# Attention scores from one product with Wq Wk^T, and expert slots with part of the choice made ahead

## The edit

The scores need only `(x Wq + bq)(x Wk + bk)^T`, which is `x (Wq Wk^T) x^T` with terms of the biases. Wq Wk^T is now formed on the chip at the start from a transposed copy of the weights, each group has one product with it (2 chunks in place of the 4 of q and k), and the raw normalised rows, copied by ScalarE to `xn_t`, take the place of q. A term that depends on the key's token is carried as an extra column of v (258 columns in place of 256), and VectorE adds it while it masks the scores. The v product of a tile now fills a bank of its own, so 4 tiles take turns in two banks, and `take_v` empties them one by one. In the slots the two best experts of 28 of the 32 tiles are chosen at the end of the stage before, the gates are computed on GpSimd, `expert` and `order` come after the indices, half of the low weights and b2 are loaded once the gates are out, and ScalarE calls Gelu once ahead of the experts.

```diff
+    FIRST_CHOSEN = TILES - GT
+
+    def wide(c4, a, b):
+        return c4[:, a:b].unsqueeze(2).to_broadcast([P, b - a, EXPERTS])
+
+    def choose(dve, steps, room, a, b, s_mx=None, s_hot=None, s_m2=None):
+
+        l = logit[:, a:b, :]
+        c = room[:, 0:TILES * EXPERTS].rearrange("p (t e) -> p t e", t=TILES)[:, a:b, :]
+        rank = room[:, TILES * EXPERTS:TILES * (EXPERTS + 2)].rearrange("p (k t) -> p k t", k=2)
+        rank_e = const("rank_e").unsqueeze(1).to_broadcast([P, b - a, EXPERTS])
+
+        def done(ins, told, n):
+            if told:
+                ins.then_inc(told, 1)
+                dve.wait_ge(told, n)
+            else:
+                steps.chain(ins)
+
+        steps.chain(dve.tensor_reduce(best[:, 0, a:b], l, AX.X, ALU.max))
+        done(dve.tensor_tensor(l, l, wide(best[:, 0, :], a, b), ALU.subtract), s_mx, 1)
+        steps.chain(dve.scalar_tensor_tensor(c, l, 0.0, rank_e, ALU.is_equal, ALU.mult))
+        steps.chain(dve.tensor_reduce(rank[:, 0, a:b], c, AX.X, ALU.max))
+        done(dve.tensor_tensor(hot[:, 0, a:b, :], c, wide(rank[:, 0, :], a, b), ALU.is_equal), s_hot, 1)
+        steps.chain(dve.scalar_tensor_tensor(c, hot[:, 0, a:b, :], TAKEN, l, ALU.mult, ALU.add))
+        done(dve.tensor_reduce(best[:, 1, a:b], c, AX.X, ALU.max), s_m2, 1)
+        steps.chain(dve.tensor_tensor(c, c, wide(best[:, 1, :], a, b), ALU.is_equal))
+        steps.chain(dve.tensor_tensor(c, c, rank_e, ALU.mult))
+        steps.chain(dve.tensor_reduce(rank[:, 1, a:b], c, AX.X, ALU.max))
+        done(dve.tensor_tensor(hot[:, 1, a:b, :], c, wide(rank[:, 1, :], a, b), ALU.is_equal), s_hot, 2)
...
-                sp.dma_start(w_sb[:, :, :], w_qkv.rearrange("(c p) n -> p c n", p=P)).then_inc(s_w, 16)
+                sp.dma_start(wqk_t[:, :, :], w_qk_t.rearrange("(c p) n -> p c n", p=P)).then_inc(s_w, 16)
+                sp.dma_start(wv_sb[:, :, 0:D], w_qkv[:, 2 * D:3 * D].rearrange("(c p) n -> p c n", p=P)).then_inc(s_wv, 16)
...
-                def take_q_k(g):
+                def take_k(g):
 
                     if g >= 2:
                         act.wait_ge(s_s, GT * (g - 1))
-                    for m in range(2 * KC):
-                        act.wait_ge(s_qk, 2 * KC * g + m + 1)
-                        to = q_t[:, g % 2, m, :] if m < KC else k_t[:, g % 3, m - KC, :]
-                        act.activation(to, bank[2 + m % 2][:, :], ACT.Identity, bias=bqk[:, m:m + 1]).then_inc(s_qks, 1)
+                    for m in range(KC):
+                        act.wait_ge(s_qk, KC * g + m + 1)
+                        act.activation(k_t[:, g % 3, m, :], bank[2 + m][:, :], ACT.Identity, bias=c_sb[:, m:m + 1]).then_inc(s_qks, 1)
+
+                def keep_rows(g):
+
+                    if g >= 3:
+                        act.wait_ge(s_s, GT * (g - 2))
+                    for k in range(KC):
+                        act.wait_ge(s_xlo, KC * g + k + 1)
+                        act.activation(xn_t[:, g % 3, k, :], bank[2 + k][:, :], ACT.Copy).then_inc(s_xt32, 1)
...
-                act.wait_ge(s_w, 16)
-                act.activation(w_hi[:, :, 0:2 * D], w_sb[:, :, 0:2 * D], ACT.Copy).then_inc(s_whi, 1)
-                act.activation(w_hi[:, :, 2 * D:3 * D], w_sb[:, :, 2 * D:3 * D], ACT.Copy).then_inc(s_whi, 1)
+                act.wait_ge(s_alg, 1)
+                act.activation(wa_hi[:, :, :], bank[0][:, :].rearrange("p (c n) -> p c n", c=KC), ACT.Copy).then_inc(s_whi, 1)
+                act.wait_ge(s_wv, 16)
+                act.wait_ge(s_ext, 6)
+                act.activation(wv_hi[:, :, :], wv_sb[:, :, :], ACT.Copy).then_inc(s_whi, 1)
                 copy_rows(0)
-                act.wait_ge(s_b, 16 * 6)
+                keep_rows(0)
+                act.wait_ge(s_b, 16 * 5)
                 for g in range(G):
-                    take_q_k(g)
+                    take_k(g)
                     if g >= 3:
...
                     round_weights(g, 0)
+                    if g < G - 1:
+                        keep_rows(g + 1)
...
                         dve.wait_ge(s_o, GT * (g - 1))
-                    for h in range(2):
-                        dve.wait_ge(s_v, 2 * g + h + 1)
-                        dve.tensor_tensor(v_sb[:, g % 3, 2 * h:2 * h + 2, :], bank[4 + h][:, :].rearrange("p (t n) -> p t n", t=2),
-                                          bv_sb[:, :].unsqueeze(1).to_broadcast([P, 2, D]), ALU.add).then_inc(s_vs, 1)
+                    for t in range(GT):
+                        dve.wait_ge(s_v, GT * g + t + 1)
+                        dve.tensor_tensor(v_sb[:, g % 3, t, :], bank[4 + t % 2][:, 0:VE], bv_sb[:, :], ALU.add).then_inc(s_vs, 1)
...
                     dve.wait_ge(s_s, GT * g + t + 1)
-                    if t:
-                        at = CONST_COLS["mask_own"][0]
-                        dve.tensor_tensor(sc[:, t % 2, 0:P + SPAN], bank[t % 2][:, 0:P + SPAN],
-                                          cst[:, at:at + P + SPAN], ALU.mult).then_inc(s_ss, 2)
-                        return
-                    dve.tensor_tensor(sc[:, t % 2, 0:P], bank[t % 2][:, 0:P], const("mask_own"),
-                                      ALU.mult).then_inc(s_ss, 1)
-                    at = CONST_COLS["mask_first"][0] + g * SPAN
-                    dve.tensor_tensor(sc[:, t % 2, P:P + SPAN], bank[t % 2][:, P:P + SPAN],
-                                      cst[:, at:at + SPAN], ALU.mult).then_inc(s_ss, 1)
+                    if t == 0:
+                        dve.wait_ge(s_vs, GT * (g + 1))
+                    at = CONST_COLS["mask_prev"][0] if t else CONST_COLS["mask_first"][0] + g * SPAN
+                    pb, tb = (g % 3, t - 1) if t else ((g - 1) % 3, GT - 1)
+                    dve.scalar_tensor_tensor(sc[:, t % 2, 0:P], bank[t % 2][:, 0:P], v_sb[:, g % 3, t, D:D + 1], const("mask_own"),
+                                             ALU.add, ALU.mult).then_inc(s_ss, 1)
+                    dve.scalar_tensor_tensor(sc[:, t % 2, P:P + SPAN], bank[t % 2][:, P:P + SPAN], v_sb[:, pb, tb, D:D + 1],
+                                             cst[:, at:at + SPAN], ALU.add, ALU.mult).then_inc(s_ss, 1)
...
+                dve.wait_ge(s_alg, 2)
+                dve.tensor_copy(c_sb[:, :], bank[1][:, 0:KC]).then_inc(s_ext, 1)
+                for k in range(KC):
+                    dve.tensor_copy(wv_sb[:, k, D:D + 1], bank[1][:, KC + k:KC + k + 1]).then_inc(s_ext, 1)
+                dve.tensor_copy(bv_sb[:, D:D + 1], bank[1][:, 2 * KC:2 * KC + 1]).then_inc(s_ext, 1)
                 dve.wait_ge(s_whi, 1)
-                dve.tensor_tensor(w_lo[:, :, 0:2 * D], w_sb[:, :, 0:2 * D], w_hi[:, :, 0:2 * D].bitcast(F32), ALU.subtract).then_inc(s_wlo, 1)
+                dve.tensor_tensor(wa_lo[:, :, :], bank[0][:, :].rearrange("p (c n) -> p c n", c=KC), wa_hi[:, :, :].bitcast(F32), ALU.subtract).then_inc(s_wlo, 1)
                 left(0)
                 dve.wait_ge(s_whi, 2)
-                dve.tensor_tensor(w_lo[:, :, 2 * D:3 * D], w_sb[:, :, 2 * D:3 * D], w_hi[:, :, 2 * D:3 * D].bitcast(F32), ALU.subtract).then_inc(s_wlo, 1)
...
                 last_turned()
+                dve.wait_ge(s_lgs, G - 1)
+                choose(dve, steps, rows[:, 0, :, :].rearrange("p t n -> p (t n)"), 0, FIRST_CHOSEN)
                 keep_logits(G - 1)
...
-                    for m in range(2 * KC):
-                        if m >= 2:
-                            pe.wait_ge(s_qks, 2 * KC * g + m - 1)
+                    pe.wait_ge(s_xt32, KC * (g + 1))
+                    for m in range(KC):
                         cols = slice(m * P, (m + 1) * P)
-                        multiply(pe, bank[2 + m % 2][:, :], lambda k: w_hi[:, k, cols], lambda k: w_lo[:, k, cols],
+                        multiply(pe, bank[2 + m][:, :], lambda k: wa_hi[:, k, cols], lambda k: wa_lo[:, k, cols],
                                  lambda k: xn_hi[:, k, :], lambda k: xn_lo[:, k, :], KC, nothing, s_qk)
                     if g == 0:
                         pe.wait_ge(s_wlo, 2)
-                    for h in range(2):
-                        if g >= 1:
-                            pe.wait_ge(s_vs, 2 * g + h - 1)
-                        for t in (2 * h, 2 * h + 1):
-                            rows_t = slice(t * P, (t + 1) * P)
-                            multiply(pe, bank[4 + h][:, (t % 2) * D:(t % 2 + 1) * D],
-                                     lambda k: xn_hi[:, k, rows_t], lambda k: xn_lo[:, k, rows_t],
-                                     lambda k: w_hi[:, k, 2 * D:3 * D], lambda k: w_lo[:, k, 2 * D:3 * D], KC, nothing,
-                                     s_v if t % 2 else None)
+                    for t in range(GT):
+                        if GT * g + t >= 2:
+                            pe.wait_ge(s_vs, GT * g + t - 1)
+                        rows_t = slice(t * P, (t + 1) * P)
+                        multiply(pe, bank[4 + t % 2][:, 0:VE], lambda k: xn_hi[:, k, rows_t], lambda k: xn_lo[:, k, rows_t],
```

(54 more changed lines are left out.)

## What the kernel has to compute

```python
def _L0_attn_a_ref(x, W_qkv, b_qkv, ln_w, ln_b):      # x: [2, 2048, 256]
    q, k, v = jnp.split(x @ W_qkv + b_qkv, 3, axis=-1)
    scores = jnp.einsum('bid,bjd->bij', q, k) / scale
    scores = scores * _band_mask(T, 64, x.dtype)[None, :, :]   # no softmax
    out = jnp.einsum('bij,bjd->bid', scores, v)
    return _layer_norm(out, ln_w, ln_b)

def _L0_ffn_ref(x, Wg, bg, W1, b1, W2, b2):           # 8 experts, the 2 best per token
    probs = jax.nn.softmax((x @ Wg + bg) / 5.0, axis=-1)
    vals, idx = jax.lax.top_k(probs, 2)
    gates = mask_of(idx, vals) / (vals.sum() + 1e-9)
    h = gelu(x @ W1[e] + b1[e]); out = h @ W2[e] + b2[e]
    return sum over e of gates[e] * out[e]
```

## Baseline

| | |
|---|---|
| measured time, median of 3 | 976.86 us (976.23 to 979.25) |
| profiled execution, its own time | 972.14 us |
| span in the trace | 970.4 us |
| mean granted clock of TensorE | 0.932 |
| attention, 30 to 140 us of the span | TensorE busy 110.0 of 110 us, VectorE 68.9, ScalarE 56.4, GpSimd 80.3 |
| tail of the attention, first slots and start of the experts, 155 to 215 us | TensorE busy 31.3 of 60 us, VectorE 42.2 |

### Profiler output for the unedited kernel

How to read it: one execution, slowest core, us unless ns; L and a number is a source line. 1 busy time by engine, 2 the same in 40 slices (tenths; PEclk the granted TensorE clock), 3 DMA queues, 4 the chain that set the end, 5 groups by cost and what they waited for, 6 DMA issues and landing times. The chain is left out here.

```text
span 970.4 us, 19874 instructions
## 1 busy us (share of the span) xinstructions
PE 850.3 (88%) x5560; PEld 762.1 (79%) x5560; DVE 567.2 (58%) x1436; ACT 437.8 (45%) x875; POOL 529.9 (55%) x364
## 2 busy tenths in 40 slices
PE   5999998549999999999169998996289999999994
PEld 4899997438999999999147778996279999999993
DVE  6676655665555555555156665773845555555552
ACT  2455553325555555555123332444245555555552
POOL 3488674025787777786212230110057787777863
PEclk9999999569999999999669999996689999999997
DMA  9655456753444444444351004433734544444442
GB/s 308 236 175 174 152 191 225 288 194 64 75 79 79 79 78 79 75 82 60 56 162 42 1 1 187 139 105 137 263 73 73 84 78 78 71 79 77 79 70 35
DMA packets 80770, 111.11 MB, mean 115 GB/s; under 512 B 15200, under 2 KB 67040, under 8 KB 80160
## 3 DMA queue, kind: packets, MB, share of 16 engines
q0 software_dynamic: 27264, 37.82, 24.1%
q1 hardware_dynamic: 42528, 69.93, 20.5%
q10 hardware_dynamic: 10880, 2.11, 1.2%
HBM read 62.62 MB, written 47.22 MB: 113 GB/s over the span
## 5 line engine op out<-in xcount | busy, mean ns | idle before, releaser
L1117 POOL DMA_INDIRECT m_xg<-row_table,m_idx x142 | 157.0, 1106 | 128.0 <-POOLq L896 76.3
L1225 DVE TENSOR_TENSOR m_ht_lo<-m_ht,m_ht_hi 128x512 fp32r<-128x512 f32 x142 | 98.4, 693 | 147.0 <-ACT m_ht L1175 147.0
L1174 ACT ACTIVATE m_ht_hi<-bank 128x512 fp32r<-128x512 f32 x142 | 85.0, 599 | 207.2 <-PE bank L1276 207.2
L1124 POOL DMA_INDIRECT out_x<-m_y_sc,m_idx x71 | 116.8, 1645 | 41.6 <-SPq L1147 22.6
L1124 POOL DMA_INDIRECT sum<-m_y_sc,m_idx x71 | 114.4, 1611 | 41.6 <-SPq L1147 20.7
L247 PE MATMUL bank<-w_hi,m_xt_hi 128*128 x284 | 102.4, 442 | 1.1 <-ACT m_xt_hi L1161 1.1
L247 PE MATMUL bank<-w_hi,m_ht_hi 128*128 x568 | 101.9, 301 | 1.5 <-ACT m_ht_hi L1174 1.5
L1209 DVE TENSOR_TENSOR m_h<-bank,m_b 128x512 f32<-128x512 f32 x142 | 97.0, 683 | 5.6 <-PE bank L252 5.5
L1219 DVE TENSOR_TENSOR m_y<-bank,m_b 128x256 f32<-128x256 f32 x142 | 60.3, 424 | 58.9 <-PE bank L252 57.5
L252 PE MATMUL bank<-w_hi,m_ht_lo 128*128 x568 | 90.5, 281 | 0.0
L252 PE MATMUL bank<-w_hi,m_xt_lo 128*128 x284 | 90.2, 399 | 0.0
(11 more groups left out here) (199 smaller groups left out, 1624.3 us busy)
## 6 DMA issues: line engine op xcount, KB each, us to landing
a_stage<-in_w SPq DMA_DIRECT2D x16, 512.0 KB, 4.2
w_low<-a_stage SPq DMA_DIRECT2D x16, 512.0 KB, 2.9
m_w_lo<-w_low SPq DMA_DIRECT2D x4, 2048.0 KB, 15.1
w_lo<-w_low SPq DMA_DIRECT2D x2, 2560.0 KB, 10.1
a_x_sb<-in_x SPq DMA_DIRECT2D x8, 512.0 KB, 9.4
sum<-a_x_sb SPq DMA_DIRECT2D x8, 512.0 KB, 2.9
row_table<-a_rows_sb SPq DMA_DIRECT2D x8, 512.0 KB, 3.7
m_b<-in_b SPq DMA_DIRECT2D x2, 2048.0 KB, 7.5
```

What stands on the lines that cost most here:

```text
L1117: pool.indirect_dma_start(xg[s % RING][:, :], None, table, bass.IndirectOffsetOnAxis(idx[:, s:s + 1], 0)).then_inc(s_g[s % RING], 16)
L1124: pool.indirect_dma_start(total, bass.IndirectOffsetOnAxis(idx[:, s:s + 1], 0), y_sc[s % RING][:, :], None, compute_op=ALU.add).then_inc(s ...
L1174: act.activation(ht_hi[:, :, :], in_bank, ACT.Gelu).then_inc(f_ghi, 1)
L1225: dve.tensor_tensor(ht_lo[:, :, :], ht[:, :, :], ht_hi[:, :, :].bitcast(F32), ALU.subtract).then_inc(f_glo, 1)
```

## Expected

TensorE, busy without a gap, was taken to bound the attention groups and a VectorE chain the slots. Attention +2, slots -9.8 and choice +0.6 sum to about -7 us: 976.86 to 969.5, range 955 to 979 us.

## Measured

The edit cost 0.99% of the run time.

The changed kernel takes 986.83 us (median of 8) against 976.64 of the kernel before: ratio 1.0099, 95% interval 1.0082 to 1.0116. In a second comparison the ratio is 1.0077 (1.006 to 1.0094). It is slower by about 0.9%, where 0.7% faster was forecast. (The 976.86 us ahead of the prediction is the median of the first three of the eight.) The profiled execution took 986.89 us with a span of 985.1.

The account below looks back on a forecast made before the run.

Parts of the forecast that it names:

- the gain of the shorter products turns into a wait: Attention groups: halving the q and k products removes 2.8 us a group, 22 us at most; most becomes waiting for v banks.
- such a wait costs no more than its length: Attention from the third group: tile 2 starts near 107.0 against 106.58, perhaps 0.4 us a group lost, +2 us.
- way to slower: Attention: v waits 2 us a group beyond what is removed, or TensorE's clock falls with gaps; 984 us; slower 0.12.
- the third and fourth groups lose 0.4 us at most: Attention: from the third group on nothing gained, perhaps 0.4 us a group lost, as VectorE's round starts from TensorE's logits.
- The first two groups: Start of the attention: without output rows on VectorE these groups gain 2 us each, -4 us.
- the start: Ahead of the first turn: forming Wq Wk^T costs some 4 us.
- the slots: Chain on VectorE in the slots stages: 4.9 us shorter, twice, -9.8 us.
- The smaller choice: Slots, VectorE: eleven operations shrink from 0.42 to about 0.19 us, -2.5 us a stage.
- the gates on GpSimd: Slots: three operations leave VectorE for GpSimd, 0.45 us each with the gap, -1.4 us a stage.
- Putting `expert` and `order` behind the indices: Slots: three operations leave the way to the indices, -0.7 us a stage.
- The early Gelu: ScalarE's Gelu called ahead of the experts: saves some 0.3 us a stage.
- The choice on 28 tiles: Stage before the slots: some 4.3 us of work nearly fits in VectorE's 3.73 us idle time, +0.6 us.

## Review

### Why the prediction was wrong

The forecast was 969.5 us, 0.7% faster, within 955 to 979; the kernel takes 986.83, ratio 1.0099 (1.0082 to 1.0116).

**Main cause.** From the third group of the attention on TensorE waits in each until VectorE has emptied a bank of v, and runs at half clock for some microseconds behind that wait. The products of q and k became one, 2.8 us a group shorter, but tile 2's v product now shares a bank with tile 0's, and VectorE comes to the eviction (its copy out of the bank) only behind the output rows. In a late group of the changed kernel TensorE is idle for 2.79 us, the granted clock in the 4 us behind it is 0.58 against 1.00 before, and the eight turns (transposes) of the next rows take 1.91 us against 1.03. The period is 21.0 us against 18.9. With the eviction of two tiles moved ahead in VectorE's order and nothing else, the period is 17.3 us, the turns take 1.04, the granted clock from 60 to 150 us is 1.00 against 0.89, and the kernel takes 965.73 us, ratio 0.9903 (0.987 to 0.9936).

**Right: the gain of the shorter products turns into a wait.** The prediction said that the products of q and k save 2.8 us a group, that VectorE's round holds tile 2 back, and that tile 2 would start 0.4 us later than before. In the fifth and sixth groups it starts 7.24 us into the group against 7.00, so 0.24 later; in the seventh 6.34, where VectorE was earlier. The same change of banks put alone into the kernel before gives 7.41 and 7.24 us in the fifth and sixth, with a ratio of 1.0034 (1.0011 to 1.0057). There VectorE's place in the order sets this moment, whether TensorE's products ahead of it are long or short.

**Wrong, the failed step: that such a wait costs no more than its length.** The sum took a late group as 0.4 us longer. TensorE used to be busy right up to tile 2; now it stands still first, and then works at 1.2 GHz in place of 2.4. From tile 2 to the next group takes 13.79 us against 11.92, which is 1.87 us for the same work, over four times the loss assumed; 1.62 of it has arisen by the first scores, and the rest is not attributed. Over the third to the seventh group these stretches grew by 1.70, 2.65, 1.87, 1.82 and 1.86 us, together 9.9, where the sum had nothing. The prediction named a falling clock only as its way to slower, with 984 us. The Trainium skill, page "TensorE: Matmul & The Clock Gate", part 1 (The HAM clock gate), says that the engine's default state is the slow one and that activity releases it. The traces agree for these gaps of 1.8 to 4.0 us (1.91 against 1.03 us for the same turns).

**Wrong: that the third and fourth groups lose 0.4 us at most.** Their periods grew from 16.26 to 18.71 and from 19.01 to 23.14 us. The gaps ahead of tile 2 are 3.33 and 4.00 us there. VectorE's round was taken to start with TensorE's logits, but these groups have none to wait for, and it trails by itself. Timelines of both engines in the fourth group, of the changed kernel and then of the kernel before:

```profile
68.64 0.82 PE L233 MATMUL bank<-a_xn_hi,a_wa_hi 128*128 128x512 f32 x2
...
76.73 0.75 DVE L569 TENSOR_TENSOR v_sb<-bank,bv_sb 128x258 f32<-128x258 f32 x2
77.20 0.80 PE L233 MATMUL bank<-a_wv_hi,a_xn_hi 128*128 128x258 f32 x2 [4.00 <-DVE v_sb L569]
```

```profile
61.66 0.81 PE L247 MATMUL bank<-a_xn_hi,a_w_hi 128*128 128x512 f32 x2
...
69.74 1.33 DVE L560 TENSOR_TENSOR v_sb<-bank,bv_sb 128x512 f32<-128x512 f32 x2
```

The eviction starts 8.09 us behind the first projection now and 8.08 before. It was as late before, when nothing waited for it in this group; the prediction took one later group, where VectorE was ready for it after 6.86 us, for all. The first two groups gained 0.9 and 2.6 us, where 2 each was forecast.

**Wrong in size: the start.** Forming Wq Wk^T was put at 4 us. The first projection starts 8.1 us later in one trace (22.10 against 14.01) and 4.9 in another (18.90). The wide products took 3.75 us, the narrow ones of the biases 3.41 or 1.84 (near two to one, as are the turns right behind them, 1.95 and 1.12), and the chain behind them (rounding, the low parts, the new copy of the rows, for which TensorE waits 2.73 us) follows only then. Without the product of the weights the first projection is at 14.18 us, the last is 6.6 us earlier, and the kernel takes 981.13 us, ratio 1.0059 (1.0033 to 1.0084): by the ratios 2 to 4 us of the loss of 8 to 10, with intervals that overlap.

**Wrong in size: the slots.** 4.9 us a stage were forecast. From the stage's start to the first gather 26.95 us became 23.95, so 3.0. The smaller choice and the gates on GpSimd did as computed: VectorE reaches the scan of the counts 3.85 us behind the start of the choice against 7.55, which is 3.7 where 3.9 were summed. Putting `expert` and `order` behind the indices gave nothing: the experts' stage begins when every engine has finished the slots, and the first gather starts 1.3 us behind the end of `order`, where it was 1.05 behind the end of the indices, each time VectorE's last operation of the stage. And 0.7 us went back to GpSimd's gates, as the last section shows. The early Gelu, put at 0.3 us, gave 0.1: the first Gelu starts 9.26 us behind the first gather against 9.34. The choice on 28 tiles cost 0.8 us a stage, where 0.6 was allowed for both. With the slots part alone put into the kernel before it takes 974.14 us, and the ratio is 0.9986 (0.9955 to 1.0017), not clear of zero.

What stays open: how the measured 10.2 us divide between start and groups to better than some 3 us. The profiled pair differs by 14.7 us, more than the medians, and the start alone varies by 3.2 us from one execution to the next.

### What to carry to other kernels

Where one engine's work shrinks, look up in the other engine's order when it frees the buffer that comes next: the gain becomes a wait if that operation stands late in the round, and moving it ahead can be worth more than the change itself (17 to 19 us of 984 here). Price a gap on TensorE as its length plus what the next microseconds cost at half clock, and check the clock of the windows behind it. An operation moved behind another saves nothing where the next stage waits for both.

### What the runs showed of the hardware that was not expected

Gaps of 1.8 to 2.8 us in groups that are otherwise busy without a break were enough for the low clock behind them: 0.64 over the next 4 us behind the 1.78, 0.58 behind the 1.88 and the 2.79. Gaps of 1.38 and 1.47 us, in the early groups of the kernel with the earlier eviction, left the clock behind them at 1.00 and the turns at 1.04 us. Behind a gap of 1.68 us in the kernel without the product of the weights the clock was 1.00 too, over the next 4 us. Each is one gap in one trace, and no run varied the length of a gap alone.

Two operations of VectorE of 8 columns took three times as long as before while GpSimd worked on the gates. Timeline of both engines in the changed kernel's first slots, then the same operation before:

```profile
207.88 0.62 POOL L1071 TENSOR_TENSOR m_second_gate<-hot,m_share 128x256 f32<-128x256 bf16 x1
208.05 0.48 DVE L1019 TENSOR_SCALAR m_tiles_needed<-m_count 128x8 f32<-128x8 f32 x1
208.57 0.17 DVE L1020 TENSOR_SCALAR m_tiles_needed<-m_tiles_needed 128x8 f32<-128x8 f32 x1
208.58 0.74 POOL L1072 TENSOR_TENSOR m_gates<-m_gates,m_second_gate 128x256 f32<-128x256 f32 x1
208.78 0.57 DVE L1021 TENSOR_SCALAR m_tiles_needed<-m_tiles_needed 128x8 f32<-128x8 f32 x1
```

```profile
192.91 0.17 DVE L1010 TENSOR_SCALAR m_tiles_needed<-m_count 128x8 f32<-128x8 f32 x1
```

Each of the two ends within 0.03 us of GpSimd's operation (208.53 against 208.50, 209.35 against 209.32), and the one between them, which started as GpSimd was between two, took 0.17. The second slots stage shows the same 0.48 and 0.57 us. The Trainium skill, page "SBUF — State Buffer", section "SBUF: two separate sides", describes a port pair that VectorE and GpSimd share under an exclusive lock, where the later one is blocked until the other ends; for VectorE it counts only for operations in a 2-port mode or with two inputs in SBUF. The two ends agree with such a block, but no row shows in which mode these operations ran. It cost 0.3 + 0.4 us a stage.
